# Keys of tile 0 ahead of its values in the head, and GpSimd's growth of the down coefficients moved behind its last value product

**Trace summary.** One profiled execution on the slowest core, in us unless ns is written; L12 is line 12 of the kernel. 1 busy time (PEld: TensorE's weight loads), 2 busy tenths in 40 slices (PEclk: granted clock), 3 DMA queues, 4 the chain that ended last, 5 costly groups with the idle time before them and its releaser, 6 DMA issues.

```text
span 746.4 us, 12940 instructions
## 1 busy us (share of the span) xinstructions
PE 687.0 (92%) x4381; PEld 588.0 (79%) x4381; DVE 621.2 (83%) x911; ACT 410.8 (55%) x760; POOL 427.5 (57%) x304
## 2 busy tenths in 40 slices
PE   6639999999999899799999999999978899999996
PEld 4418888888888888477778888888857899999986
DVE  2988999999999746789999999999877777678652
ACT  2324554545545421457777778887543566654643
POOL 2898999999999940512999776668041221020000
PEclk9958999999999999999999999999999999999999
DMA  8501100111055110514155515010010101000000
GB/s 271 229 0 38 51 29 28 28 46 39 29 182 221 64 45 28 180 39 159 61 198 198 198 42 235 29 29 16 21 44 29 37 21 44 29 29 15 9 15 21
DMA packets 28642, 56.43 MB, mean 76 GB/s; under 512 B 3408, under 2 KB 24656, under 8 KB 27440
## 3 DMA queue, kind: packets, MB, share of 16 engines
q1 hardware_dynamic: 23408, 47.64, 17.8%
q0 software_dynamic: 1872, 5.11, 2.5%
q10 hardware_dynamic: 3312, 3.02, 1.2%
HBM read 48.55 MB, written 7.21 MB: 75 GB/s over the span
## 4 chain that ended last, share of the span: by engine, by line
PE 65%; DVE 13%; ACT 7%; POOL 6%; issue 5%; DMA 3%; SPq 0%; ACTq 0%; DVEq 0%; POOLq 0%
PE bank L742 32%; PE bank L751 19%; PE bank L1004 8%; PE bank L759 4%; POOL PRODV L624 3%; DVE SLOT_r L1998 2%; DVE PRODV_r L1998 2%; POOL PRODV L626 2%; DVE STC L2086 1%; DMA XS<-normal_rows,INV 1%; ACT L1510 1%; DVE PRODQ L1610 1%; DVE bank L1619 1%; ACT XS L1510 1%; DVE NM L2136 1%
## 5 line engine op out<-in xcount | busy, mean ns | idle before, releaser
L624 POOL TENSOR_TENSOR PRODV<-SHARED 128x2048 f32<-128x2048 f32 x32 | 144.6, 4519 | 10.3 <-DVE bank L1691 5.6
L742 PE MATMUL bank<-ROWS,SLOT 128*128 128x128 f32 x1024 | 122.5, 278 | 0.4
L742 PEld LDWEIGHTS bank<-ROWS,SLOT 128*128 128x128 f32 x1024 | 118.0, 193 | 2.9 <-ACT G L1235 2.8
L718 POOL TENSOR_TENSOR RS<-VE,MHALF 128x2 f32<-128x2 f32 x16 | 13.1, 818 | 148.3 <-DVE VE L2093 148.3
L626 POOL TENSOR_TENSOR PRODV<-PRODV 128x1024 f32<-128x1024 f32 x32 | 74.8, 2338 | 2.5
L1610 DVE TENSOR_TENSOR PRODQ<-bank,SHARED 128x4096 f32<-128x4096 f32 x16 | 70.8, 4422 | 5.4 <-PE bank L742 4.6
L1619 DVE TENSOR_REDUCE bank<-PRODQ 128x256 f32<-128x4096 f32 x16 | 70.7, 4419 | 0.1
L641 POOL DMA_INDIRECT XS<-normal_rows,INV x23 | 28.9, 1255 | 66.8 <-PE bank L759 44.7
L1998 DVE TENSOR_TENSOR PRODQ_r<-SLOT,ROWS_r 128x1024 fp32r<-128x1024 f32 x44 | 62.2, 1446 | 1.5 <-ACT ROWS_r L1417 1.5
L1998 DVE TENSOR_TENSOR W_r<-SLOT,PRODQ_r 128x1024 fp32r<-128x1024 f32 x44 | 58.5, 1330 | 2.0 <-ACT PRODQ_r L1384 1.8
L742 PE MATMUL bank<-SLOT,HA 128*128 128x256 f32 x256 | 58.4, 381 | 1.8 <-DVE HA L1805 1.8
(11 more groups left out here) (278 smaller groups left out, 1917.3 us busy)
## 6 DMA issues: line engine op xcount, KB each, us to landing
SLOT<-wexp SPq DMA_DIRECT2D x9, 3072.0 KB, 11.4
ROWS<-xT SPq DMA_DIRECT2D x16, 128.0 KB, 2.2
SHARED<-ctxT SPq DMA_DIRECT2D x16, 128.0 KB, 2.3
X<-x SPq DMA_DIRECT2D x16, 128.0 KB, 2.4
normal_rows<-ROWS SPq DMA_DIRECT2D x16, 128.0 KB, 1.7
WET<-ctxT SPq DMA_DIRECT2D x4, 512.0 KB, 8.7
out<-X SPq DMA_DIRECT2D x16, 128.0 KB, 1.7
expert_rows<-YS ACTq DMA_DIRECT2D x12, 128.0 KB
```

The source lines that it names most:

```text
L624: gp.tensor_tensor(o, pr, v, ALU.mult).then_inc(s["av_prod"], 1)
L742: last = pe.matmul(dst, lhs(k), rhs(k), start=(k == 0), stop=(k == chunks - 1))
```

**Old kernel.**

- median of 3 runs: 746.03 us
- profiled execution: 748.22 us, span 746.4 us
- PE / PEld busy: 687.0 / 588.0 us (92% / 79%)
- DVE, ACT, POOL busy: 621.2, 410.8, 427.5 us
- DMA: 56.43 MB, mean 76 GB/s
- chain that ended last: PE 65%, DVE 13%, ACT 7%, POOL 6%, issue 5%, DMA 3%

**Computes.**

```python
# x, ctx: (4, 512, 256); two layers of gated cross attention and gated feed-forward
x = x + tanh(g_xattn[0]) * L0_xattn(layernorm(x), ctx)        # per row: 16x16 scores over 16 heads
x = x + tanh(g_ffn[0]) * L0_ffn(layernorm(x))                 # shared GEGLU + the argmax expert of 8
x = x + tanh(g_xattn[1]) * L1_xattn(ctx, ctx, layernorm(x))   # attention over 512 rows, with biases
x = x + tanh(g_ffn[1]) * L1_ffn(layernorm(x))                 # butterfly(gelu(butterfly(x @ W_exp))) @ W_con
# L0_xattn: Q, K, V = x@Wq.T, ctx@Wk.T, ctx@Wv.T, seen as (row, head h, i)
qk = einsum('blih,bljh->blij', Q, K) / 4
out = einsum('blij,bljh->blih', softmax(qk), V) @ Wo.T
# butterfly: 10 stages of 2x2 blocks over 1024 features; the weights of all stages are folded
# into W_exp and W_con on the chip (the "growth" of the up and down coefficients is 7 low stages)
```

**Modification.** In the head the context tile and the key and value weights are loaded ahead of x and xT of tile 0, x of tile 0 comes in two halves, and the output, gate and router weights come later in the queue. TensorE makes tile 0's keys (256 columns, bank 6), then its queries, then its values; ScalarE copies the keys alone, and the scores of tile 0 wait for that copy. VectorE guards tile 0's variance behind the first scores. GpSimd grows the up coefficients before tile 0's root. Tile 1's queries come before the pair products. The tanh of the gates is taken one step later.

Behind the last value product GpSimd grows the down coefficients at once, into the buffers KV and EC, with the last root between the last two stages; before, this came behind the first two fetches. The routing tables PLACE and TOPS move to the upper half of PRODQ.

```diff
-        PLACE = x2[:, after_rt:after_rt + T * 2 * NT].rearrange("p (t n) -> p t n", t=T)
+        PLACE = flatA[:, 2048:2048 + T * 2 * NT].rearrange("p (t n) -> p t n", t=T)
...
             sp.dma_start(WQ0[:, :, :], wq0.rearrange("(k p) n -> p k n", p=P)).then_inc(wq_in, 16)
-            load_turned(0, 0)
+            sp.dma_start(CTX[:, 0, :, :], ctxT[:, 0:P].rearrange("(k p) t -> p k t", p=P)).then_inc(w_in, 16)
             sp.dma_start(WKV0[:, :, :], wkv0.rearrange("(k p) n -> p k n", p=P)).then_inc(w_in, 16)
-            sp.dma_start(X[:, 0, :], x[0:P, :]).then_inc(tile_in[0], 16)
+            sp.dma_start(XT[0], xT[:, 0:P].rearrange("(k p) t -> p k t", p=P)).then_inc(tile_in[0], 16)
+            for h in range(2):
+                rows = slice(h * P // 2, (h + 1) * P // 2)
+                sp.dma_start(X[rows, 0, :], x[rows, :]).then_inc(tile_in[0], 16)
             load_tile(0, 1)
-            for w, src in ((WO0, wo0), (WG, wg)):
...
             load_tile(1, 0)
+            for w, src in ((WO0, wo0), (WG, wg)):
...
                 if (t0 := of(0)) is not None and first(t0, 1):
+                    grown_up()
                     first_root(t0)
-                    grown_up()
...
             sweep_a(gp, step)
-            second_root(T - 1)
+            gp.wait_ge(coef_in[1], 16)
+            v = COEF[1][:, 0:16]
+            for k in reversed(range(LOW - 1)):
+                if k == 0:
+                    second_root(T - 1)
+                w = (KV[:, 0, :] if k % 2 else EC)[:, 0:1024 >> k]
+                grow_down(k, v, w)
+                v = w
+            settle()
+            gp.nop().then_inc(e_down, 1)
...
             fetch(0)
             fetch(1)
...
-            gp.wait_ge(coef_in[1], 16)
-            v = COEF[1][:, 0:16]
-            for k in reversed(range(LOW - 1)):
-                w = bufs[0 if k % 2 else 2][:, 0:1024 >> k]
-                grow_down(k, v, w)
-                v = w
-            settle()
-            gp.nop().then_inc(e_down, 1)
             fetch(2)
...
                     product(PB[5][:, 0:D], lambda k: rounded(ONES[:, :]), lambda k: WQ0[:, k, :], KD,
-                            s["wq_mean"])
+                            s["early_ps"])
+                    pe.wait_ge(w_in, 32)
+                    product(PB[6][:, 0:D], lambda k: CTX[:, 0, k, :], lambda k: WKV0[:, k, 0:D], KD, s["early_ps"])
                     pe.wait_ge(s["wq_ready"], 1)
                     queries(t0)
-                    pe.wait_ge(w_in, 16)
...
+                    product(PB[4][:, D:2 * D], lambda k: CTX[:, 0, k, :], lambda k: WKV0[:, k, D:2 * D], KD,
+                            s["kv_done"])
...
+                    if first(t0, 1):
+                        act.wait_ge(s["early_ps"], 2)
+                        act.activation(KV[:, 0, 0:D], PB[6][:, 0:D], ACT.Copy).then_inc(early_sb, 1)
...
                 dve.wait_ge(s["q_done"], n + 1)
-                dve.wait_ge(s["kv_sb"], n + 1)
+                if first(t1, 1):
+                    dve.wait_ge(early_sb, 1)
+                else:
+                    dve.wait_ge(s["kv_sb"], n + 1)
...
                     scores(t1)
+                    if first(t1, 1):
+                        guarded_first(t1)
...
-                if t0 is not None:
+                if t0 is not None and not first(t0, 1):
                     guarded_first(t0)
```

More of the change, by code:

```diff
@@ L179, in build @@
         EC = x2[:, KF * W1P:KF * W1P + F]
-        after_rt = KF * W1P
-        PLACE = x2[:, after_rt:after_rt + T * 2 * NT].rearrange("p (t n) -> p t n", t=T)
-        after_place = after_rt + T * 2 * NT
-        TOPS = x2[:, after_place:after_place + T * (NT + 1)].rearrange("p (t n) -> p t n", t=T)
+        PLACE = flatA[:, 2048:2048 + T * 2 * NT].rearrange("p (t n) -> p t n", t=T)
+        after_place = 2048 + T * 2 * NT
+        TOPS = flatA[:, after_place:after_place + T * (NT + 1)].rearrange("p (t n) -> p t n", t=T)
         HERE = flatV[:, KF * D:KF * D + T * P].rearrange("p (t m) -> p t m", t=T)
@@ L194, in build @@
         XSTL = [v.rearrange("p (k t) -> p k t", k=KD) for v in (x2[:, 14 * D:15 * D], x2[:, 15 * D:16 * D])]
-        assert after_place + T * (NT + 1) <= 13 * D
+        assert KF * W1P + F <= 13 * D
         TMPZ = EB[:, 1, :].rearrange("p (a d) -> p a d", a=4)
@@ L268, in build @@
         exact = sem("exact")
-        tanh_s = sem("tanh_s")
+        early_sb = sem("early_sb")
         names = """qk_prod scores rowmax shifted exp_done sums a_ready av_read ln1_mean ln1_var ln1_eps
-        ln1_rstd wq_mean wq_ready ln2_stats ln2_agg ln2_eps ln2_rstd xn2_ready x1_ready q_done
+        ln1_rstd early_ps wq_ready ln2_stats ln2_agg ln2_eps ln2_rstd xn2_ready x1_ready q_done
         kv_done kv_sb x2T_done x2T_sb aT_done aT_sb o_done gate_done lg_sb
@@ L457, in _ @@
             sp.dma_start(WQ0[:, :, :], wq0.rearrange("(k p) n -> p k n", p=P)).then_inc(wq_in, 16)
-            load_turned(0, 0)
+            sp.dma_start(CTX[:, 0, :, :], ctxT[:, 0:P].rearrange("(k p) t -> p k t", p=P)).then_inc(w_in, 16)
             sp.dma_start(WKV0[:, :, :], wkv0.rearrange("(k p) n -> p k n", p=P)).then_inc(w_in, 16)
-            sp.dma_start(X[:, 0, :], x[0:P, :]).then_inc(tile_in[0], 16)
+            sp.dma_start(XT[0], xT[:, 0:P].rearrange("(k p) t -> p k t", p=P)).then_inc(tile_in[0], 16)
+            for h in range(2):
+                rows = slice(h * P // 2, (h + 1) * P // 2)
+                sp.dma_start(X[rows, 0, :], x[rows, :]).then_inc(tile_in[0], 16)
             load_tile(0, 1)
-            for w, src in ((WO0, wo0), (WG, wg)):
-                sp.dma_start(w[:, :, :], src.rearrange("(k p) n -> p k n", p=P)).then_inc(wg_in, 16)
-            sp.dma_start(GATE[:, :], gates.partition_broadcast(P)).then_inc(wg_in, 16)
             sp.dma_start(COEF[0][:, 0:NCOEF], uplow).then_inc(coef_in[0], 16)
@@ L469, in _ @@
             load_tile(1, 0)
+            for w, src in ((WO0, wo0), (WG, wg)):
+                sp.dma_start(w[:, :, :], src.rearrange("(k p) n -> p k n", p=P)).then_inc(wg_in, 16)
+            sp.dma_start(GATE[:, :], gates.partition_broadcast(P)).then_inc(wg_in, 16)
             sp.dma_start(WET[:, :, :], weT.rearrange("(c p) d -> p c d", p=P)).then_inc(we_in, 16)
@@ L632, in step, with grow_down @@
                             gp.wait_ge(s["xn2_ready"], 3 * (T - 1))
-            sweep_a(gp, step)
-            second_root(T - 1)
+            def grow_down(k, src, dst):
+                h = 64 >> k
+                cf = COEF[1][:, 16 * (h - 1):16 * (2 * h - 1)].rearrange("p (h o) -> p h o", o=2)
+                v = spread(src.rearrange("p (h o) -> p h o", o=1), 2, 2)
+                settle()
+                run(gp.tensor_tensor(dst.rearrange("p (h o) -> p h o", o=2), cf, v, ALU.mult))
+            sweep_a(gp, step)
+            gp.wait_ge(coef_in[1], 16)
[6 more added lines that the diff above has]
+                v = w
+            settle()
+            gp.nop().then_inc(e_down, 1)
             def fetch(n):
@@ L649, in _ @@
             fetch(1)
[L652 to L658, removed]
-                settle()
-                run(gp.tensor_tensor(dst.rearrange("p (h o) -> p h o", o=2), cf, v, ALU.mult))
             def high(n, m, width, stage, at):
@@ L830, in step @@
                     product(PB[5][:, 0:D], lambda k: rounded(ONES[:, :]), lambda k: WQ0[:, k, :], KD,
-                            s["wq_mean"])
+                            s["early_ps"])
+                    pe.wait_ge(w_in, 32)
+                    product(PB[6][:, 0:D], lambda k: CTX[:, 0, k, :], lambda k: WKV0[:, k, 0:D], KD, s["early_ps"])
                     pe.wait_ge(s["wq_ready"], 1)
                     queries(t0)
-                    pe.wait_ge(w_in, 16)
-                if t0 is not None:
+                    product(PB[4][:, D:2 * D], lambda k: CTX[:, 0, k, :], lambda k: WKV0[:, k, D:2 * D], KD,
+                            s["kv_done"])
+                elif t0 is not None:
                     n = num(t0)
                     pe.wait_ge(tile_in[t0[1]], 48 * t0[0] + 48)
-                    if not first(t0, 1):
-                        pe.wait_ge(s["kv_sb"], n)
+                    pe.wait_ge(s["kv_sb"], n)
                     product(PB[4][:, :], lambda k: CTX[:, t0[1], k, :], lambda k: WKV0[:, k, :], KD,
                             s["kv_done"])
-                    if first(t0, 2) and not first(t0, 1):
+                    if t4 is None:
+                        queries(t0)
+                    if first(t0, 2):
                         pair_products()
@@ L847, in step @@
                     normal_rows(t3)
-                if t0 is not None and not first(t0, 1):
+                if t0 is not None and t4 is not None:
                     queries(t0)
@@ L1309, in step @@
                         act.wait_ge(s["av_prod"], 2 * n - 2)
-                    act.activation(KV[:, t0[1], :], PB[4][:, :], ACT.Copy).then_inc(s["kv_sb"], 1)
```

(10 more changed lines are left out.)

**Predicted.** The prediction took the head to be bounded by a serial chain, not throughput, and the expert stage's start by a late third fetch. 746.0 - 4.2 - 4.0 = 737.8, say 738 us, range 735.5 to 741.5.

**Outcome.** Change in run time: -0.46%.

The changed kernel takes 742.69 us (median of 21 runs, 739.08 to 746.52) against 746.03 us before (21 runs, 744.68 to 748.98). The ratio is 0.9954, 95% interval 0.9943 to 0.9966: 3.3 us faster. Forecast were 738 us, range 735.5 to 741.5.

The account below looks back on a forecast made before the run.

Parts of the forecast that it names:

- The head: Start of the kernel: scores need only queries and copied keys, starting near 10.5 us instead of 14.84; gain about 4.2 us.
- a shift of the first scores shifts everything behind it: First stage: VectorE, then GpSimd run without a gap until 54 us, so the 4.2 us pass on if loads keep up.
- The expert stage: Its start: growth moved into GpSimd's idle stretch, third fetch leaves near 303 us; sum up to 5 us, 4 counted.
- the slow products behind the wait: Expert stage, TensorE behind the third fetch: the 2.77 us wait goes and products shrink from 4.34 towards 2.76 us.
- The strongest way to the other side: Late loads or growth cost the head its 4 us, expert stage stays, VectorE pays in drain: near 748 us; slower 0.02.

Follow-up runs that it names:

- the growth alone: Kernel before with only the growth of the down coefficients, PLACE and TOPS moved as in the change: 746.26 us, ratio 0.9988; repeated 746.32 us, 0.9991.
- the head alone: Changed kernel with the down coefficients' growth, PLACE and TOPS put back as before: 747.92 us, ratio 1.0003; repeated 745.26 us, 0.9973.
- the repeat: The changed kernel measured once more, nothing altered, against the kernel before: 743.56 us against 746.73, ratio 0.9957.

**Why the direction was right and the size more than twice too large.**

The time went from 746.03 to 742.69 us, 3.3 us; forecast were 8.2 us, in two terms.

**The head, forecast 4.2 us.** The forecast said that tile 0's scores would start earlier, because they no longer wait for the copy of the values and the row sums, and that this shift would move everything behind it, as long as the loads keep up. The first half holds: the scores start at 8.72 to 9.62 us in the five traces with the new head unaltered, and at 13.16 to 14.84 in four with the old head, on average 9.10 against 13.62, 4.5 us. That this is close to 4.2 is luck. The scores were forecast at 10.5 us (10.6 in the sum) and came 1.4 us earlier (x, whose landing was put at 8.4 us, was there at 7.3 to 7.8); and the trace that gave 14.84 was a late one, with a granted clock of 0.63 from 8 to 12 us where the three others had 1.00 and 13.2 to 13.3 us.

What failed is the step that a shift of the first scores shifts everything behind it. Between the scores and the first value product stands tile 0's exponential, and ScalarE has it in its list behind three copies of products of layer-two weights. TensorE makes these products only once their weights have landed, between 15.8 and 16.7 us; they take 4.5 us at the full clock and up to 7.4 at the low one, so the exponential did not run before 20.7 to 24.2 us, however early the scores were. In the first trace of before the copies were done 2.79 us ahead of the exponential, so the 4.2 us could not all pass even there; in both traces of the kernel with the old head and the growth moved, the exponential already stood behind them (25.12 and 23.62 us). The first value product starts at 24.69 on average with the old head and at 22.68 with the new, 2.0 us earlier, and the first fetch behind the first stage at 298.83 and 297.45, 1.4 us. With ScalarE's copies put behind the exponential, nothing else changed, the first value product started at 20.35 and the fetch at 295.23 us, although the products ran at the low clock, and the kernel took 741.80 us against 747.13 (0.9922, 0.9896 to 0.9948; the changed kernel 0.9954, 0.9943 to 0.9966). This is the main cause of the shortfall: the head wins 4.5 us and gives 2.5 of them back at ScalarE's order, with TensorE's clock deciding how many.

A further 0.6 us is lost between there and the steady part. The change also moves the queries of tiles 1 to 3 ahead within their steps, and tile 3's had stood just ahead of the shared expert's first 32 products, in a stretch where the clock is low in all traces (granted 0.50 to 0.66 from 52 to 60 us). Without the 1.9 us of queries in front these 32 products take 5.4 to 6.6 us in the five traces with the new head, where they took 4.3 to 5.0 in four with the old one. From the transposes ahead of them to their end it is 7.9 us on average for 7.2. That the moved queries are the reason was not tried by itself.

**The expert stage, forecast 4.0 us.** The forecast said that with GpSimd's growth out of the way the third fetch leaves before a 3 MB load instead of behind it, and that TensorE's wait for it goes, with the slow products behind the wait. The mechanism was right: the wait is gone (2.77 us in the first trace of before, none with the growth early), and with the growth early but that fetch held back behind the load the stage took 230.02 us again, against 226.94, and the kernel 747.92 us, no faster than before (1.0009). The rival, that VectorE's lowering gains from having no GpSimd work beside it, was worth 0.6 us at most. The size was taken from one trace, and there it held (230.61 to 226.94, 3.7 us). But that execution was a bad one for this stage. In another of the kernel before the stage took 228.20 us: TensorE's clock was low at its start, the first transposes came 1.2 us later after the first fetch, the growth ended 0.9 us earlier by the same measure, and the fetch landed as TensorE came to it, after a wait of 0.23 us. With the old growth beside the new head it once took 228.49 us, with a wait of 2.20 us but the clock full behind it. Of four traces with the old growth the mean is 229.4 us, of six with growth and fetch early 227.1: 2.3 us. The term that was mis-sized is thus the wait of 2.77 us with the slow products behind it (4.34 for 2.77 us): some executions lack one or the other. Compared at a like start it is 1.6 to 3.7 us where the clock was full from 296 to 300 us, and 0.1 us where it was low (228.20 before, 228.10 with the growth early), one trace each.

**The seam to the second layer** was not in the forecast. It took 27.6 to 31.2 us from the last but one product of hidden rows to the first row maximum, with and without either part of the change: the first gathers of rows (from the first issue to VectorE's sum of these rows) took 4.7 to 4.8 us in eight traces and 6.3 to 6.9 in three, and TensorE's clock fell ahead of the second layer's first products in all but the first trace of before and the one in which the gap was filled. It is no cause of the measured difference as far as the traces tell, since repeats of the same kernel fall on either side (6.34 and 4.79 us, 6.92 and 4.75). It may have hidden each part alone, which is not shown: the growth alone measured 0.9988 and 0.9991, the head alone 1.0003 and 0.9973, with intervals of 0.13 to 0.25% to either side.

The sum of the two means of traces, 1.4 + 2.3 = 3.7 us, agrees with the 3.3 us measured (3.2 us in the repeat, 0.9957). The range of 735.5 to 741.5 us was also too narrow for what one trace can tell: the four heads and four stages of the old kinds differ by 2.8 and 2.4 us among themselves, and a difference of two single traces carries both. What stays open is why the two parts alone gain less than the whole, 0.7 to 0.9 us for the growth and about 0.9 for the head on average; their intervals only just allow it, and those of the growth alone reach 2.3 us in one of its two sets only. A delay of the routing by the moved growth is not the reason: from the end of the last value product to the first fetch all eleven traces take 27.85 to 27.87 us. The low clock at the start of the stage, which takes the growth's gain away, was seen in two of four traces with the old head and in none of seven with the new one; whether that is more than chance is not shown.

The strongest way to the other side, the head giving back all and VectorE paying in the drain (748 us), did not come about: the six steps of the growth ran between 272.6 and 280.6 us and VectorE's routing work behind them kept its durations.

Of the clock, the Trainium skill ("TensorE: Matmul & The Clock Gate", "What's actually happening") says that the half-rate clock is the idle state and that activity releases the full one, and that the same kernel can see it at another moment in each run. The traces here agree: behind gaps of 1.45 and 1.43 us of TensorE's work, in two traces of the same head, the granted clock from 16 to 20 us was 1.00 in one and 0.64 in the other. The page "SBUF — State Buffer" ("SBUF: two separate sides") of the Trainium skill says that a GpSimd instruction that reads SBUF and a VectorE instruction with two inputs in SBUF lock each other out of a shared port. The traces agree: two lowerings took 4.48 us beside GpSimd's growth and 2.36 without it.

**What to carry to other kernels.**

When work is moved forward on one engine, follow the freed result through every engine's own list up to the operation that bounds the next stretch; here one exponential behind three unrelated copies held 2.5 of 4.5 us, and a move of two lines on ScalarE brought the kernel from 0.9954 to 0.9922 of before (measured in two sets of runs, with intervals that just overlap). The trace of before has the number to ask for: how long the next operation's engine stood idle ahead of it, here 2.79 us, is the most that an earlier input can win there while the work ahead of it in that list stays where it is. When a term comes from a wait behind a transfer or from products behind a gap of TensorE, ask for a second trace before it is summed: the same code differed by 2 to 3.5 us at three places. And where a fetch is short and a long load is about to be issued, send the fetch well ahead: 4.3 us ahead of the load it landed after 3.2 to 3.4 us, 0.7 us ahead after 8.5, and to hold it back alone cost 3.1 us.

**What the runs showed that was not expected.**

- A low clock of TensorE can take another wait away: with the clock at 0.57 from 296 to 300 us the kernel before went through the expert stage 2.4 us faster than with 1.00. In that trace the growth ended earlier against TensorE and the third fetch landed as it was wanted; that one came of the other is read from two traces and not tried.
- Extra products that only fill a gap of 2.3 us paid: with 12 of them ahead of the second layer's transposes (and 8 in the head, where the one repeat without them was as early) the seam was 1.1 us shorter, and the kernel took 741.54 us for 743.56.
- The same gathers of 128 rows, at the same place of the same program, took 4.75 or 6.92 us from the first issue until their rows were summed.
